# Sandwich transformer layer: a new order of issue on every engine, and the products of the last four groups on VectorE

### Which function is being tuned?

```python
def _L0_attn_ref(...):
    Q = (hidden_states @ Wq.T + bq)...   # 16 heads of 16; K is computed and never used
    V = (hidden_states @ Wv.T + bv)...
    attn_logits = jnp.einsum('bhtd,lhd->bhtl', Q, latent) / math.sqrt(HD)   # 64 latents
    topk_logits, topk_idx = jax.lax.top_k(attn_logits, K_TOP)               # K_TOP = 4
    attn_weights = jax.nn.softmax(topk_logits, axis=-1)
    weighted = jnp.einsum('bhtk,bhtkd->bhtd', attn_weights, selected)
    attn_output = (weighted + V)...
    return attn_output @ Wo.T + bo

def _L0_ffn_ref(x, lut, gate_idx, up_idx, down_idx):      # HIDDEN 256, INTER 688, LUT 16
    _ghost_linear = lambda x, idx: einsum('bsh,oh->bso', x, lut[idx])
    h = jax.nn.silu(_ghost_linear(x, gate_idx)) * _ghost_linear(x, up_idx)
    return _ghost_linear(h, down_idx)

x = x + _layernorm(_L0_attn_ref(_layernorm(x), ...))      # x is 1 x 2048 x 256, float32
x = x + _layernorm(_L0_ffn_ref(_layernorm(x), ...))
```

### Which lines change?

The lists of calls of TensorE, ScalarE, VectorE and Pool are in a new order, and so are the loads that the SyncE queue issues. The set of `POOL_PICKS` loses tile 0 of groups 4 to 7: their `probs` is a call of VectorE's list instead of Pool's, and their shifted logits go into `pr`. Nothing else differs; the functions that the lists call are the same. The diff is cut: the SyncE part is whole, of TensorE, VectorE and Pool the first part stands, and of the rest one stretch of TensorE (groups 5 to 7) and one of VectorE.

```diff
@@ -56,7 +56,7 @@
 
 LOADS = [(0, 1), (1, 1), (2, 2), (4, 4)]
 
-POOL_PICKS = {(0, 0), (1, 0), (2, 0), (3, 0), (4, 0), (5, 0), (6, 0), (7, 0)}
+POOL_PICKS = {(0, 0), (1, 0), (2, 0), (3, 0)}
 
 
 def build(nc, x_d, wq_d, bq_d, wv_d, bv_d, wo_d, bo_d, lb_d, lw_d, lut_d, idx_d, out_d):
@@ -289,22 +289,22 @@
             sp.dma_start(bqv[:, 0, :], bq_d).then_inc(s_wq, 16)
             sp.dma_start(lb32[:, :, :], lb_d.rearrange("(c p) n -> p c n", p=P)).then_inc(s_lb, 16)
             repeat_indices(0)
+            repeat_indices(1)
             load_x(1)
-            repeat_indices(1)
+            repeat_indices(2)
             sp.dma_start(w32[:, 1, :, :], wv_d.rearrange("(c p) n -> p c n", p=P)).then_inc(s_wv, 16)
             sp.dma_start(bqv[:, 1, :], bv_d).then_inc(s_wv, 16)
-            repeat_indices(2)
+            repeat_indices(3)
             sp.dma_start(lw[:, :, :], lw_d.rearrange("p (j n) -> p j n", j=J)).then_inc(s_lw, 16)
+            repeat_indices(4)
             sp.dma_start(w32[:, 2, :, :], wo_d.rearrange("(c p) n -> p c n", p=P)).then_inc(s_wo, 16)
             for r in (0, BO_LO):
                 sp.dma_start(bo32[r:r + 1, :], bo_d.rearrange("(a n) -> a n", a=1)).then_inc(s_wo, 16)
-            repeat_indices(3)
+            repeat_indices(5)
             load_x(2)
-            repeat_indices(4)
-            repeat_indices(5)
-            load_x(3)
             repeat_indices(6)
             repeat_indices(7)
+            load_x(3)
             repeat_indices(8)
             for g in range(G):
                 store(g)
@@ -479,210 +479,210 @@
             look_up(0, 2)
             look_up(0, 3)
             logits(0, 0)
-            logits(0, 1)
             look_up(1, 0)
             look_up(1, 1)
+            look_up(1, 2)
+            logits(0, 1)
+            look_up(1, 3)
+            weights_rest(0)
             turn_x(1)
-            weights_rest(0)
-            look_up(1, 2)
-            look_up(1, 3)
+            v(0)
             look_up(2, 0)
+            weights_rest(1)
             look_up(2, 1)
             look_up(2, 2)
-            weights_rest(1)
+            q(1)
+            logits(1, 0)
             look_up(2, 3)
-            q(1)
             look_up(3, 0)
+            logits(1, 1)
             look_up(3, 1)
             weights_rest(2)
-            logits(1, 0)
             look_up(3, 2)
-            v(0)
-            logits(1, 1)
+            turn_probs(0, 0)
             look_up(3, 3)
+            turn_probs(0, 1)
+            weights_rest(3)
             look_up(4, 0)
             look_up(4, 1)
-            weights_rest(3)
             look_up(4, 2)
-            turn_probs(0, 0)
+            weigh(0)
             look_up(4, 3)
-            turn_probs(0, 1)
+            look_up(5, 0)
+            attn_out(0)
+            look_up(5, 1)
             weights_rest(4)
-            look_up(5, 0)
-            look_up(5, 1)
             look_up(5, 2)
-            weigh(0)
             turn_x(2)
             look_up(5, 3)
             weights_rest(5)
-            attn_out(0)
             q(2)
             look_up(6, 0)
             look_up(6, 1)
             look_up(6, 2)
+            turn_residual(0)
             look_up(6, 3)
             logits(2, 0)
-            logits(2, 1)
-            turn_residual(0)
+            gate_up(0, 0)
             weights_rest(6)
-            gate_up(0, 0)
-            look_up(7, 0)
-            turn_probs(1, 0)
             v(1)
             gate_up(0, 1)
+            logits(2, 1)
+            gate_up(0, 2)
+            turn_probs(1, 0)
+            look_up(7, 0)
+            look_up(7, 1)
             turn_probs(1, 1)
-            look_up(7, 1)
             look_up(7, 2)
+            look_up(7, 3)
+            weigh(1)
+            gate_up(0, 3)
             turn_x(3)
 ...
             gate_up(5, 0)
             weigh(6)
             gate_up(5, 1)
-            down(4, 0)
+            down(4, 3)
             attn_out(6)
-            down(4, 1)
-            down(4, 2)
+            down(4, 4)
+            down(4, 5)
             gate_up(5, 2)
-            down(4, 3)
             turn_probs(7, 0)
-            down(4, 4)
             gate_up(5, 3)
-            down(4, 5)
+            down(5, 0)
+            gate_up(5, 4)
             turn_residual(6)
+            down(5, 1)
+            gate_up(5, 5)
+            down(5, 2)
+            v(7)
+            gate_up(6, 0)
             turn_probs(7, 1)
-            gate_up(5, 4)
-            v(7)
-            down(5, 0)
-            gate_up(5, 5)
+            gate_up(6, 1)
             weigh(7)
-            gate_up(6, 0)
-            down(5, 1)
-            attn_out(7)
-            down(5, 2)
-            gate_up(6, 1)
             down(5, 3)
             down(5, 4)
+            down(5, 5)
+            attn_out(7)
             gate_up(6, 2)
-            down(5, 5)
             gate_up(6, 3)
-            turn_residual(7)
+            down(6, 0)
             gate_up(6, 4)
-            down(6, 0)
             down(6, 1)
             gate_up(6, 5)
             down(6, 2)
+            turn_residual(7)
+            down(6, 3)
+            down(6, 4)
             gate_up(7, 0)
 ...
@@ -1310,344 +1310,348 @@
             one_hot(0, 1)
             one_hot(0, 2)
             one_hot(0, 3)
+            one_hot(1, 0)
+            q_lo(0)
             negative_identity()
-            q_lo(0)
-            one_hot(1, 0)
             one_hot(1, 1)
             one_hot(1, 2)
             one_hot(1, 3)
+            one_hot(2, 0)
             top(0, 0, 0)
             top(0, 0, 1)
             top(0, 0, 2)
-            one_hot(2, 0)
             one_hot(2, 1)
+            top(0, 0, 3)
             one_hot(2, 2)
-            top(0, 0, 3)
-            one_hot(2, 3)
             top(0, 1, 0)
             top(0, 1, 1)
             xT_lo(1)
             top(0, 1, 2)
             top(0, 1, 3)
+            one_hot(2, 3)
+            mark(0, 0, 0)
+            sums(0, 0)
+            mark(0, 0, 1)
+            reciprocals(0, 0)
+            mark(0, 0, 2)
             one_hot(3, 0)
-            sums(0, 0)
+            mark(0, 0, 3)
+            sums(0, 1)
+            q_lo(1)
+            reciprocals(0, 1)
             one_hot(3, 1)
             one_hot(3, 2)
-            mark(0, 0, 0)
-            mark(0, 0, 1)
-            mark(0, 0, 2)
+            mark(0, 1, 0)
+            top(1, 0, 0)
+            mark(0, 1, 1)
+            top(1, 0, 1)
+            mark(0, 1, 2)
+            top(1, 0, 2)
+            mark(0, 1, 3)
             one_hot(3, 3)
+            probs(0, 1)
             one_hot(4, 0)
-            q_lo(1)
-            reciprocals(0, 0)
+            wo_lo()
             one_hot(4, 1)
-            mark(0, 0, 3)
-            sums(0, 1)
-            mark(0, 1, 0)
-            reciprocals(0, 1)
-            mark(0, 1, 1)
-            top(1, 0, 0)
-            mark(0, 1, 2)
-            top(1, 0, 1)
-            mark(0, 1, 3)
-            top(1, 0, 2)
             one_hot(4, 2)
-            probs(0, 1)
             one_hot(4, 3)
-            wo_lo()
+            top(1, 0, 3)
             one_hot(5, 0)
-            one_hot(5, 1)
-            one_hot(5, 2)
-            one_hot(5, 3)
-            top(1, 0, 3)
-            one_hot(6, 0)
             top(1, 1, 0)
             top(1, 1, 1)
             top(1, 1, 2)
+            attn_lo(0)
+            one_hot(5, 1)
+            mark(1, 0, 0)
+            sums(1, 0)
+            one_hot(5, 2)
+            one_hot(5, 3)
+            one_hot(6, 0)
+            one_hot(6, 1)
+            mark(1, 0, 1)
+            xT_lo(2)
+            add_attn(0)
+            one_hot(6, 2)
+            one_hot(6, 3)
             top(1, 1, 3)
-            attn_lo(0)
-            one_hot(6, 1)
-            mark(1, 0, 0)
-            xT_lo(2)
-            sums(1, 0)
-            one_hot(6, 2)
+            mark(1, 0, 2)
+            one_hot(7, 0)
+            one_hot(7, 1)
             reciprocals(1, 0)
-            mark(1, 0, 1)
-            one_hot(6, 3)
-            add_attn(0)
-            mark(1, 0, 2)
             q_lo(2)
+            rT_lo(0)
             mark(1, 0, 3)
+            one_hot(7, 2)
             sums(1, 1)
-            one_hot(7, 0)
             mark(1, 1, 0)
             top(2, 0, 0)
+            top(2, 0, 1)
+            top(2, 0, 2)
+            gate(0, 0)
             reciprocals(1, 1)
-            top(2, 0, 1)
-            rT_lo(0)
+            hidden(0, 0)
+            top(2, 0, 3)
             mark(1, 1, 1)
-            top(2, 0, 2)
             mark(1, 1, 2)
-            top(2, 0, 3)
             mark(1, 1, 3)
-            one_hot(7, 1)
-            one_hot(7, 2)
+            sums(2, 0)
+            one_hot(7, 3)
             probs(1, 1)
+            one_hot(8, 0)
+            gate(0, 1)
             top(2, 1, 0)
+            one_hot(8, 1)
             top(2, 1, 1)
+            hidden(0, 1)
+            gate(0, 2)
             top(2, 1, 2)
 ...
+            mark(4, 1, 2)
```

(220 more changed lines are left out.)

549 lines of the change are left out of this document (247 added, 302 removed).

### What did one profiled run look like?

How to read it: one execution, slowest core, us unless ns; L and a number is a source line. 1 busy time by engine, 2 the same in 40 slices (tenths; PEclk the granted TensorE clock), 3 DMA queues, 4 the chain that set the end, 5 groups by cost and what they waited for, 6 DMA issues and landing times.

```text
span 244.1 us, 6242 instructions
## 1 busy us (share of the span) xinstructions
PE 217.1 (89%) x2057; PEld 185.1 (76%) x2057; DVE 203.8 (83%) x1059; ACT 159.7 (65%) x421; POOL 193.3 (79%) x226
## 2 busy tenths in 40 slices
PE   0599739989799989998999999999999998999991
PEld 0454426655587948998899989989999988899990
DVE  4689999999999989998999899889999955446451
ACT  2248873686677868987587765768648627654541
POOL 6766929478999899799989999989898895275441
PEclk9999977999799999999999999999999999999997
DMA  6985563413000000000100010010001001001011
GB/s 153 228 222 133 105 164 101 87 24 68 0 4 0 3 0 5 0 0 4 43 3 0 3 46 1 4 43 3 1 3 43 1 4 43 3 0 43 3 43 43
DMA packets 8099, 10.23 MB, mean 42 GB/s; under 512 B 1282, under 2 KB 7044, under 8 KB 8068
## 3 DMA queue, kind: packets, MB, share of 16 engines
q1 hardware_dynamic: 7540, 8.73, 12.9%
q0 software_dynamic: 528, 1.11, 3.3%
HBM read 5.52 MB, written 2.10 MB: 31 GB/s over the span
## 4 chain that ended last, share of the span: by engine, by line
PE 48%; POOL 22%; DVE 13%; ACT 8%; issue 4%; DMA 2%; SPq 1%; POOLq 0%; DVEq 0%; ACTq 0%
PE GU L319 6%; PE GU L321 5%; PE GU L320 5%; POOL rn L1678 5%; POOL pr L1718 5%; POOL pr L1713 4%; DVE hot L1257 3%; DVE m L1204 3%; PE LP L376 3%; PE GU L462 3%; PE X L396 3%; PE LP L367 3%; PE Y L462 2%; DMA pT<-lb_in 2%; PE X L319 2%
## 5 line engine op out<-in xcount | busy, mean ns | idle before, releaser
L319 PE MATMUL GU<-rThi,fhi 128*128 128x256 f32 x176 | 52.0, 295 | 2.0 <-DVE rTlo L1137 1.1
L321 PE MATMUL GU<-rThi,flo 128*128 128x256 f32 x176 | 50.0, 284 | 0.0
L320 PE MATMUL GU<-rTlo,fhi 128*128 128x256 f32 x176 | 49.9, 284 | 0.0
L1725 POOL TENSOR_TENSOR hlo<-gates,hhi 128x256 fp32r<-128x256 f32 (+1 forms) x48 | 35.1, 736 | 11.7 <-ACT hhi L704 11.5
L1204 DVE MAX8 m<-lg 128x8 f32<-128x68 f32 x256 | 37.3, 214 | 0.5 <-ACT lg L739 0.5
L319 PEld LDWEIGHTS GU<-rThi,fhi 128*128 128x128 f32 x176 | 33.5, 191 | 4.8 <-DVE gates L1247 1.9
L1718 POOL TENSOR_TENSOR pr<-pr,r 128x1024 f32<-128x1024 f32 x16 | 31.2, 1948 | 3.5 <-DVE r L1227 3.4
L321 PEld LDWEIGHTS GU<-rThi,flo 128*128 128x128 f32 x176 | 33.6, 191 | 0.0
L320 PEld LDWEIGHTS GU<-rTlo,fhi 128*128 128x128 f32 x176 | 33.6, 191 | 0.0
L1257 DVE TENSOR_SCALAR hot<-rep,sought 128x2048 bf16<-128x2048 bf16 (+1 forms) x36 | 28.8, 831 | 1.4 <-DMA rep<-rep 1.4
L810 ACT ACTIVATE gates<-GU 128x256 f32<-128x256 f32 (+1 forms) x48 | 18.0, 378 | 17.0 <-PE GU L321 16.9
(11 more groups left out here) (144 smaller groups left out, 675.6 us busy)
## 6 DMA issues: line engine op xcount, KB each, us to landing
rep<-rep SPq DMA_DIRECT2D x24, 128.0 KB, 2.5
out<-rep SPq DMA_DIRECT2D x8, 256.0 KB, 2.1
rep<-idx_in POOLq DMA_DIRECT2D x8, 128.0 KB, 3.8
x<-x_in SPq DMA_DIRECT2D x1, 1024.0 KB, 8.0
x<-x_in SPq DMA_DIRECT2D x2, 256.0 KB, 3.8
x<-x_in SPq DMA_DIRECT2D x1, 512.0 KB, 4.8
pT<-wq_in SPq DMA_DIRECT2D x1, 256.0 KB, 3.9
pT<-lb_in SPq DMA_DIRECT2D x1, 256.0 KB, 5.6
```

Source lines behind the costliest of these rows:

```text
L319: pe.matmul(out, lh, rh, start=first, stop=False, skip_group_check=True)
L320: pe.matmul(out, lh, rl, start=False, stop=False, skip_group_check=True)
L321: return pe.matmul(out, ll, rh, start=False, stop=last, skip_group_check=True)
L1725: pool.tensor_tensor(hlo[0:rows, f, :], h32[0:rows, f % 2, :], hhi[0:rows, f, :].bitcast(F32), ALU.subtract).then_inc(s_hlo, 1)
```

### What were the times without the change?

| | before |
|---|---|
| time, median of 3 (us) | 246.93 (245.06 to 248.8) |
| profiled execution's own time (us) | 245.92 |
| its span (us) | 244.1 |
| granted TensorE clock, mean | 0.973 |
| busy: TensorE / VectorE / ScalarE / Pool (us) | 217.1 / 203.8 / 159.7 / 193.3 |
| chain that ended last: TensorE / Pool / VectorE / ScalarE | 48% / 22% / 13% / 8% |
| one MAX8, one MATCH_REPLACE8 (VectorE, ns) | 214, 208 |
| one one-hot (VectorE, ns) | 831 |
| one `probs` product: Pool, VectorE (median ns) | 2394, 1226 |

### Faster or slower?

Change in run time: +1.5%.

The changed kernel took 249.76 us (median of four, 248.78 to 250.81), the kernel before 246.51 us beside it: ratio 1.0152, 95% interval 1.008 to 1.0225. That is slower, by about 1.5%; the interval ends just above 2%. The profiled execution took 250.81 us, its span is 249.0 us against 244.1 us. It is the longest of the four, so the 4.9 us between the two traces is more than the 3.25 us between the medians. Some executions of one and the same kernel take about 3 us longer than the others, and ratios are formed without the longest of these.

A forecast was written before the change was run, and what follows sets the result against it. The prediction took TensorE to bound the kernel from about 60 us on. It summed 246.9 - 1.5 (earlier first rTlo) - 1.0 (Pool's relief) = 244.4 us, with a range of 239.8 to 249.0 us.

The forecast's parts named there:

- TensorE bounds the kernel from 60 us on, and the idle time lies at the front.: Whole kernel: TensorE busy 98.25 of 100 us from 100 to 200 us; idle 16.64 us of the first 60.
- The new VectorE order puts 3.4 us of top and mark pieces behind the first `rTlo` and one one-hot of 0.83 us ahead of it, so it comes 2.6 us earlier, and 1.5 us of that remain.: Front, group 0: TensorE's first gate and up product waits 1.1 us for VectorE's rTlo; about 1.5 us saved.
- Taking index pieces earlier saves little.: Index loads and repeats: little saved, as VectorE waited only 1.4 us in all for repeated indices.
- Pool's relief brings 1 us at the normed residual.: Groups 4 to 7: 9.6 us leaves Pool; of TensorE's 2.9 us wait for the normed residual, 1 us is saved.
- VectorE has room for 4.9 us of products in the middle.: 100 to 200 us: VectorE has 7.9 us free, so 4.9 us more fits, with only 3 us to spare.
- The rival priced at 253 us: Middle: VectorE becomes the limit, TensorE stalls on two gate buffers per group, 253 us; chance 0.10 for slower by over 2%.
- both savings in it: 1.5 us from an earlier first rTlo in the front, 1.0 us from Pool's relief at the normed residual.

### Why was the prediction wrong?

**The main cause.** A one-hot, with which VectorE prepares the look-up of the feed-forward weights, stands still while certain Pool instructions run, and in the changed order more of them meet such instructions in the first 43 us. Three one-hots between 32 and 41 us took 7.0 us instead of 2.1 us, and the first five 4.9 us instead of 3.4 us. In front of VectorE's product for the first group the standing still adds up to 6.4 us, against 3.0 us in the kernel before. The product starts 3.2 us late, the low part of the first group's residual (`rTlo`) 4.4 us late, and TensorE, which has no slack behind 100 us (98.15 of 100 us busy), cannot take it back: the median grew by 3.25 us, the traced execution by 4.9 us.

Two runs carry this. With the first 43 us of all lists and the loads put back the kernel took 247.12 us, beside 246.77 us of the kernel before, so the loss is made there. With three Pool instructions of the first group cut to a sixteenth and no call moved, it took 245.79 us instead of 249.76 us, and the product came 6.3 us earlier. The same cut moved the product of the kernel before by 0.2 us only. That the standing still is the cause is shown by these starts; how much of the 4 us it is worth is not, because the cut also takes work from Pool, and the shortest of four executions of the kernel before with the cut, 244.74 us, lay 2.0 us under the 246.77 us that it took without; the other three took 248.6 to 248.9 us.

**TensorE bounds the kernel from 60 us on, and the idle time lies at the front.** Right. Behind 100 us TensorE's idle time changed by 0.4 us, and the outcome was decided in the front.

**The new VectorE order puts 3.4 us of top and mark pieces behind the first `rTlo` and one one-hot of 0.83 us ahead of it, so it comes 2.6 us earlier, and 1.5 us of that remain.** This step failed: `rTlo` came 4.4 us later. The pieces did change places as counted, but two things were wrong in it.

The first is the wait. VectorE's own list did not set the start of `rTlo`. In the kernel before VectorE was already done with those pieces and stood idle for 0.25 us, until ScalarE had made the high part; ahead of that, TensorE had waited 0.7 us for Pool's normed residual. Taking pieces away in front of an instruction that waits for another engine wins nothing at that place. In the changed kernel VectorE stood idle for 1.48 us there, because the whole chain from the product through the attention output to the residual came late. TensorE's own wait of 1.1 us for `rTlo` did go away, as a look-up and a logits call now stand in between, and that did not make up for it.

The second is the durations, and with them the cause above. The step counted instructions with their means. But 0.83 us is the mean of one-hots that take 0.74 us alone and up to 2.8 us beside a Pool instruction, in the profile before already:

```profile
27.60 3.46 DVE L1257 TENSOR_SCALAR hot<-rep,sought 128x2048 bf16<-128x2048 bf16 x2
...
28.58 1.93 POOL L1698 TENSOR_TENSOR pr<-lg,m 128x1024 f32<-128x1024 f32 x1
```

Two one-hots took 3.46 us instead of 1.40 us there, and ended 0.55 us behind Pool's shift. The duration of this instruction depends on what Pool does at the time, and the change moved both lists. The mean of 831 ns against 746 ns for the median, with a maximum of 2783 ns, was there to be seen in the trace of before.

**Taking index pieces earlier saves little.** In the trace it costs. Four index loads issued by Pool ahead of its constants let the load of Wq land 5.4 us after its issue instead of 3.9 us, and the latent blocks 8.4 instead of 5.6 us. Pool then made the low part of the latent blocks just when the one-hots began. With the loads and the start of the lists put back alone, the product of the first group came 2.4 us earlier and the kernel took 248.39 us. The intervals of the two times overlap (1.0079 to 1.0136 and 1.008 to 1.0225 of the kernel before), so the time does not show the cost by itself.

**Pool's relief brings 1 us at the normed residual.** It did not come. With the products on VectorE and the old front the kernel took 246.22 us, ratio to before 1.0014 (0.9977 to 1.0051), and TensorE's wait for the normed residual was 2.8 us, against 2.9 us before and 3.5 us in the changed kernel.

**VectorE has room for 4.9 us of products in the middle.** Right: it went from 92.07 to 96.06 us of the stretch from 100 to 200 us, and TensorE's busy time there stayed the same. The rival priced at 253 us, VectorE as the limit of the middle, did not happen; the time ended on the slow side by a way that the prediction did not have.

**The range.** 239.8 to 249.0 us missed 249.76 us by 0.8 us. The forecast that the change stays within 2% came true at 1.0152, but not by its sum: both savings in it, 1.5 and 1.0 us, did not come, and a loss of 3.25 us that it did not have stood in their place. That this loss stayed under 2% was luck. The risk had been looked for only in the middle.

**What is open.** How much of the 1.5% is the start and how much the three one-hots at 32 to 41 us is known only roughly. With the start put back the product came 2.4 of 3.2 us earlier again and the residual 2.4 of 4.4 us, but the kernel only 1.4 of 3.25 us, with overlapping intervals; and the first one-hot scatters between 11.2 and 12.7 us over executions with the changed start. The parts do not add up to the loss, as the new order would also have won 2.0 us by having three one-hots fewer ahead of the product.

### What carries over to other kernels?

Before a saving is counted from pieces taken away in front of an instruction, look at what ended the idle time just before it. If that was another engine, here ScalarE with 0.25 us, the engine's own list is not what holds it up, and the chain behind the wait has to be followed instead.

When an order of calls is changed, an instruction on one engine may change its length because of what runs beside it on another. Before adding up means, look at minimum, median and maximum of each large group; where the maximum is over three times the median (2783 against 746 ns here), put the timelines of the two engines side by side and find the partner. Then keep the long instructions of the partner away from it in time, beside instructions that are not disturbed, and keep a consumer from standing right behind what was moved; moving three one-hots out of Pool's way alone gained nothing here (250.75 us, against 249.76 us).

### What did the runs show of the hardware?

Where a VectorE one-hot (`tensor_scalar`, bf16, one input) met a Pool instruction with two inputs, it did not get ahead until that ended. It ended 0.55 to 0.56 us behind the end of the Pool instruction, three times (at 31.06 us in the kernel before, at 34.57 and 40.71 us in the changed one), and a one-hot in a row takes 0.66 us. It goes the other way as well. In the kernel before, Pool's norm of two tiles of x (one input) took 1.11 us at 5.8 us, and 2.95 us at 16.5 us, beside four one-hots:

```profile
5.80 1.11 POOL L1678 TENSOR_SCALAR xn<-x,nm,rstd_x 128x256 f32<-128x256 f32 x2
...
16.51 2.95 POOL L1678 TENSOR_SCALAR xn<-x,nm,rstd_x 128x256 f32<-128x256 f32 x2
```

VectorE's marks (`match_replace`) beside Pool's two scalings and the product took 0.20 to 0.22 us, as everywhere; they are not disturbed. The Trainium skill, page "SBUF — State Buffer", section "Who interferes with whom", says that VectorE in its two-port modes, which `tensor_scalar` can enter, and Pool take a shared pair of ports as an exclusive lock for a whole instruction, and that whoever issues first keeps it. This case's traces agree with the lock: 2.65 us for a one-hot of 0.74 us, ended 0.56 us behind Pool's instruction. They do not show who issued first: by the recorded starts the one-hot did (31.92 us, Pool's instruction 32.10 us), and yet the one-hot was the one that waited. Which mode the one-hots run in no trace here shows either.

With four loads issued by Pool at once, those of SyncE's queue landed later: the latent blocks after 8.4 us instead of 5.6 us. Over all traces it is 6.9 to 8.6 us in the five kernels with this start and 5.4 to 6.2 us in the six with the old one. The Trainium skill, page "DMA: Bandwidth & Descriptors", section "Queues, rings and completion order", says that each DMA engine takes turns between the queues that have work for it. The later landing of SyncE's load agrees with that; no run here shows the turns themselves.
